# Head mixing: the value loads issued by SyncE behind the keys and queries instead of by GpSimd

### What is the reference?

```python
q, k, v = (x @ W.T + b).reshape(B, S, H, D)      # H = 16 heads, D = 16, for Wq, Wk, Wv
q, k = rope(q), rope(k)
qk = einsum("bshd,bstd->bsht", q, k) / sqrt(D)   # 16 x 16 scores inside each token
att = softmax(qk, axis=-1)
out = einsum("bsht,bstd->bshd", att, v)
x = layernorm(x + swapaxes(out, 1, 2).reshape(B, S, E) @ Wo.T + bo)
```

### What does the change do?

The eight loads of a half's values leave GpSimd's loop and stand in SyncE's, behind the sixteen loads of keys and queries of the same half, with the same waits; for the first two halves SyncE waits for the blanking of VB too. The semaphores of these loads become ones that the phase clears at its end.

```diff
-        v_in = [ph.kept_sem(f"v_in{i}") for i in range(2)]
+        v_in = [ph.sem(f"v_in{i}") for i in range(2)]
...
             @block.sync
...
                     for a in range(A):
                         e.dma_start(KB[16 * a:16 * a + 16, n % 2, :, 16 * a:16 * a + 16], src_qk[n, 1, a]).then_inc(k_in[n % 2], 16)
                         e.dma_start(Qc[16 * a:16 * a + 16, n % 2, :, 0:H], src_qk[n, 0, a]).then_inc(q_in[n % 2], 16)
+                    if n < 2:
+                        e.wait_ge(blank, 5)
+                    need(e, pv_ready, 2 * n - 2)
+                    for i in range(2):
+                        e.wait_ge(v_out[i], 16 * (n + 1))
+                    for a in range(A):
+                        e.dma_start(VB[16 * a:16 * a + 16, n % 2, :, 16 * a:16 * a + 16], src_v[n, a]).then_inc(v_in[n % 2], 16)
             @block.gpsimd
...
-                    if i < NH:
-                        need(e, pv_ready, 2 * i - 2)
-                        for j in range(2):
-                            e.wait_ge(v_out[j], 16 * (i + 1))
-                        for a in range(A):
-                            e.dma_start(VB[16 * a:16 * a + 16, i % 2, :, 16 * a:16 * a + 16], src_v[i, a]).then_inc(v_in[i % 2], 16)
```

### What did one profiled run look like?

The page is one execution under the profiler, slowest core; times in us unless marked ns, Lnnn a source line. Parts: engine busy times, 40 slices in busy tenths (PEclk is TensorE's granted clock), DMA queues, the critical chain, the costliest instruction groups (busy, mean ns, idle before and its releaser), DMA issues. The chain is left out here.

```text
span 1994.0 us, 29250 instructions
## 1 busy us (share of the span) xinstructions
PE 1685.5 (85%) x9846; PEld 1095.8 (55%) x9846; DVE 1314.5 (66%) x2461; ACT 910.6 (46%) x2005; POOL 461.8 (23%) x722
## 2 busy tenths in 40 slices
PE   6999999985978989999993778998799574567997
PEld 5344444454867866566661543443677453456886
DVE  4899999956656655675654569997744433355676
ACT  2587878764533432233331246776433543423221
POOL 1210000031221026822224331000413712132011
PEclk9799999997989989999996779999899676865999
DMA  6131111010000056331212324221100665321000
GB/s 211 43 93 33 41 33 41 25 64 19 1 9 1 33 196 255 33 91 59 66 48 95 93 70 125 61 60 33 60 1 1 65 75 55 49 17 62 9 17 19
DMA packets 141439, 117.66 MB, mean 59 GB/s; under 512 B 91034, under 2 KB 112554, under 8 KB 139372
## 3 DMA queue, kind: packets, MB, share of 16 engines
q1 hardware_dynamic: 129196, 92.15, 18.5%
q0 software_dynamic: 12096, 23.64, 4.8%
HBM read 74.44 MB, written 41.29 MB: 58 GB/s over the span
## 5 line engine op out<-in xcount | busy, mean ns | idle before, releaser
L628 DVE TENSOR_REDUCE l_MX_s<-l0a_SM 128x2 f32<-128x1024 f32 x256 | 303.7, 1221 | 20.5 <-PE l0a_SM L617 20.1
L694 ACT ACTIVATE l0a_PT<-l0a_ST 128x512 f32<-128x512 f32 x512 | 271.6, 603 | 91.8 <-PE l0a_ST L686 91.7
L628 DVE TENSOR_REDUCE l2x_MX_s<-l2a_SM 128x2 f32<-128x1024 f32 x128 | 150.6, 1218 | 22.0 <-PE l2a_SM L617 21.9
L694 ACT ACTIVATE l2a_PT<-l2a_ST 128x512 f32<-128x512 f32 x256 | 138.1, 599 | 57.7 <-PE l2a_ST L686 57.1
L686 PE MATMUL l0a_ST<-l_QA_s,l_KA_s 50*128 50x512 f32 x512 | 146.2, 434 | 0.7 <-ACT l0a_PT L694 0.7
L707 PE MATMUL l0a_PV<-l0a_PT,l_VA_s 128*32 128x512 f32 x1024 | 138.1, 611 | 3.0 <-ACT l0a_PT L694 0.4
L1424 PE MATMUL l1e_UG<-l1e_wall_s,l1e_XTb_s 128*128 x312 | 140.4, 592 | 0.0
L617 PE MATMUL l0a_SM<-l_KA_s,l_QA_s 48*128 48x512 f32 x512 | 135.6, 492 | 5.3 <-DVE l_MX_s L628 4.5
L1517 DVE TENSOR_TENSOR l1e_H_s<-l1e_SU_s,l1e_UG 128x512 f32<-128x512 f32 x55 | 37.8, 687 | 122.0 <-PE l1e_UG L1424 122.0
L686 PEld LDWEIGHTS l0a_ST<-l_QA_s,l_KA_s 50*128 50x128 f32 x512 | 70.4, 190 | 75.8 <-ACT l0a_PT L694 40.5
L617 PEld LDWEIGHTS l0a_SM<-l_KA_s,l_QA_s 48*128 48x128 f32 x512 | 53.2, 191 | 91.5 <-issue 54.0
(11 more groups left out here) (497 smaller groups left out, 4386.1 us busy)
## 6 DMA issues: line engine op xcount, KB each, us to landing
l1e_wall_s<-l_w SPq DMA_DIRECT2D x8, 1536.0 KB, 18.6
l_QA_s<-l_Qs SPq DMA_DIRECT2D x64, 96.0 KB, 2.3
l_KA_s<-l_Ks SPq DMA_DIRECT2D x128, 48.0 KB
l2x_QA_s<-l_Qs SPq DMA_DIRECT2D x192, 32.0 KB, 1.8
l_gathered<-l1e_zero_s SPq DMA_DIRECT2D x1, 4992.0 KB, 17.2
l1e_Xg_s<-l_gathered SPq DMA_DIRECT2D x39, 128.0 KB, 2.1
l1c_G_s<-l_results SPq DMA_DIRECT2D x16, 256.0 KB, 6.0
l2x_KA_s<-l_Ks SPq DMA_DIRECT2D x64, 64.0 KB, 1.9
```

The source lines that it names most:

```text
L628: e.tensor_reduce(to, SM[:, number["max", u, i] % 2], AXX, ALU.max).then_inc(mx_done, 1)
L694: e.activation(PT[:, (u * NS + s) % 4, a, :], ST[:, n % 3, :], ACT.Exp).then_inc(exp_done, 1)
```

### What were the times without the change?

| what | value |
|---|---|
| time, median of 3 runs | 1990.12 us (1989.25 to 1995.55) |
| the profiled execution: its own time | 1995.27 us |
| the profiled execution: its span | 1994.0 us |
| granted TensorE clock, mean of the span | 0.904 |
| busy in the span: PE, DVE, ACT, POOL | 1685.5, 1314.5, 910.6, 461.8 us |
| SyncE's key and query loads: first, and last query load | 1567.35, 1755.3 us |
| GpSimd's value loads: first, last | 1568.3, 1750.0 us |

### What was predicted before the run?

Neither TensorE nor bandwidth was taken to set the pace, but a round trip through all engines, stopping at GpSimd from the fifth iteration on. Sum: 1990 - 30 + 5 + 1 = 1966 us, range 1957 to 1979.

### Did it help?

New time over old: 0.985, so faster.

The changed kernel takes 1958.38 us (median of 4 runs, 1956.62 to 1967.58) against 1989.68 us (4 runs, 1985.66 to 1995.55): 31 us less, a ratio of 0.985 with a 95% interval of 0.981 to 0.9889. The profiled execution took 1957.31 us, its span is 1956.0 us and its mean granted clock 0.916. Behind L1817 the changed kernel's lines have numbers one to seven higher (L1871 is now L1872).

The account below looks back on a forecast made before the run.

Parts of the forecast that it names:

- Each of four waits near 7.9 us loses about 7.6, 30 us in all: In iterations 4 to 7, GpSimd's value loads delay rstd for VectorE; removing them saves about 7.6 us each, 30 us.
- SyncE can take the eight loads; they fit into the shortened iteration: SyncE's queue: eight more loads cost 5 to 6 us, 19 us per half against a shortened iteration of 23 us.
- The rival in which its queue backs up: SyncE's issues back up to a microsecond each, a half takes about 30 us, nothing is gained: 1996 us; slower 0.03.
- The bias addition starts eleven microseconds earlier and delays the first half's loads by about 6 us; lighter traffic returns 1: At the start, GpSimd's addition near 1562 instead of 1573.41 catches a rotation: loads about 6 us later, 5 us in the sum.
- The last half's keys arrive barely in time, 1 us: In head mixing's last half, keys arrive barely in time; 1 us is added to the forecast.

Follow-up runs that it names:

- run 32: Not a follow-up run: part of "had just run 32 small matmuls", what TensorE did before the projection matmul in the second half of iteration 3.

### Why was the prediction right in its main step, and where it missed?

The main cause: GpSimd's small arithmetic for the layer norm no longer stands behind eight value loads in its in-order queue. Before, VectorE waited 32.6 us for it in the phase; after, 0.8 us; and the four iterations that had the stall fell from 124.0 to 90.5 us. It was shown from both sides. With the loads left on GpSimd and only the order of the two blocks exchanged, the kernel took 1955.95 us; with the loads on SyncE and the stall put back by a wait and five clears of a scratch tile, 1993.78 us, against 1991.19 us of the kernel before in the same series.

- *Each of four waits near 7.9 us loses about 7.6, 30 us in all.* Right: 31.8 us of wait went. With only the wait for the stores kept and no loads issued, the kernel took 1969.58 us and VectorE waited 10.9 us, so about 10 of the 32 us were the wait with the small arithmetic behind it, and the rest the issuing.
- *SyncE can take the eight loads; they fit into the shortened iteration.* Right, with room: they take 4.12 us (5 to 6 had been expected, from 0.65 us a load; before, the sixteen loads of keys and queries ran from 1651.67 to 1662.83, 0.70 us each), and in iteration 4 of the changed kernel SyncE is through at 1662.35, 15.1 us after it issued the last store of values at 1647.26, in an iteration of 22 us. The rival in which its queue backs up did not occur. The Trainium skill's page DMA: Bandwidth & Descriptors, section "Issuing engines are not separate DMA queues", holds that spreading issues over engines saves only the time of the issuing sequencer, usually small beside the transfer. The trace of the kernel before agrees for a single load, 0.63 us of issuing against 5.2 us to landing. But eight in a row took GpSimd 4.97 us, and they stood ahead of arithmetic on the chain that set the pace.
- *The bias addition starts eleven microseconds earlier and delays the first half's loads by about 6 us; lighter traffic returns 1.* The delay was right, 6.5 us (first key load at 1573.84 instead of 1567.35): the addition of 8.86 us began at 1562.20 instead of 1573.41 and held a rotation on VectorE for 8.21 us. But the return was mis-sized: from the first key load to the first scores it is 10.7 us instead of 13.9, so 3.2 us came back and about 3 remained, not 5. With the loads left on GpSimd it was 13.8 us (1564.8 to 1578.62); with them on SyncE and the bias addition held back until four rotations were done 10.8 us (1571.3 to 1582.13). Which part of this is the traffic of the value loads and which their queue was not separated.
- *The last half's keys arrive barely in time, 1 us.* Wrong: the scores of iteration 9 waited 0.59 us, for the attention output of VectorE, as they had before, and not for keys. Over the phase a key load lands in 2.9 us where it took 4.8 (medians).
- *Not foreseen:* iterations 2 and 3 took 42.5 us instead of 47.6, though no layer norm is waited for in them. TensorE was busy for 31.1 us in them instead of 36.4, with the same program, at a mean granted clock of 0.79 and 0.92 instead of 0.70 and 0.78. So this is TensorE's granted clock, between its levels of 1.2 and 2.4 GHz. Who issues the loads does not decide it alone. With the loads on SyncE the two iterations took 42.5 us, 43.3 with the wait for the stores kept, 44.7 with the whole stall put back and 47.3 with the bias addition held back; with the loads on GpSimd 47.6 us, and 45.6 in the exchanged order. These are single executions, and a small share of the loads is not excluded. With the bias addition held back, iteration 3 took 24.2 us at a mean clock of 0.71, where the changed kernel, with the same instructions, took 20.4 us at 0.92. In the second half of iteration 3 a projection matmul of 512 columns took 0.63 us before and 0.40 us after; in both, TensorE had just run 32 small matmuls behind a wait of about 1 us. Why the clock came out differently is left open.

In the two profiled executions the terms add up to the phase: +3.1 at the start, -5.2 in iterations 2 and 3, -33.5 in 4 to 7, -0.7 behind them, -36.2 us. The medians differ by 31 us: the profiled execution of before was 5.6 us above its median and that of after 1.1 below, and 1.7 us of their difference lie outside the phase. The predicted 1966 us was 7.6 us too high: 3 come from the start and the last keys, about 2 from the wait (31.8 instead of 30). The remaining 3 were not traced to a cause; they are less than the spread of the runs, 10 us before and 11 after, and the shorter iterations 2 and 3, which no term of the forecast held, may be a part of them. The range of 1957 to 1979 held by 1.4 us at its low end.

### What carries over to other kernels?

In an in-order queue, look at what stands behind a slow or waiting instruction, not at the engine's busy share: GpSimd was 23% busy, and two of its operations, under a microsecond together, held the other engines for 7.9 us in an iteration. When the profile shows a small operation released late by an idle-looking engine, exchange the order in that engine's queue first; here it gave as much as moving the loads to another engine. And ask what the freed queue now does earlier: the bias addition came forward and blocked VectorE at the phase's start.

### What did the runs show of the hardware that was not expected?

- GpSimd's long addition holds some operations of VectorE and lets others pass. The rotation, which reads two SBUF operands, stood 8.21 us instead of 0.42. It did so whichever started first: in the changed kernel it starts 0.94 us behind the addition, in the kernel before 0.41 us ahead of it, and there it stood 9.52 us. With the addition moved to 1577.91 to 1586.77, the maxima and subtractions of the scores, which read the scores from PSUM, ran through it at their usual 0.69 us (timelines of GpSimd and VectorE in the kernel with the bias held back):

```profile
1577.91 8.86 POOL L1840 TENSOR_TENSOR X<-X,bias 128x4096 f32<-128x4096 f32 x1 [10.48 <-DVE l3a_RO_s L2020]
...
1584.12 0.69 DVE L2026 TENSOR_REDUCE l3a_mx_s<-l3a_SC 128x32 f32<-128x512 f32 x1 [6.38 <-PE l3a_SC L1873]
1584.84 0.69 DVE L2029 TENSOR_TENSOR raw<-l3a_SC,l3a_mx_s 128x512 f32<-128x512 f32 x1
```

  The Trainium skill's page SBUF — State Buffer, section "Who interferes with whom", says that a VectorE instruction with two SBUF inputs contends with a GpSimd instruction that reads SBUF, while one with at most one SBUF input, outside the two-port modes, does not. The traces agree in both halves: the rotation was held for 8.21 us, and the maxima and subtractions kept their 0.69 us.

- By the pages' rows of the queues, the value loads were 2,048 packets in GpSimd's queue (12,096 before, 10,048 after) and add about 33,800 to SyncE's (129,196 and 162,988), yet the DMA engines' share of the phase fell from 0.52 to 0.40, and a value load lands in 2.9 instead of 5.2 us. With the order alone exchanged, loads on GpSimd, the landing stayed at 5.0 us. Which property of the two queues makes this was not tried.
